# A shifted-window transformer block: fc2 ahead of a transpose, two products on GpSimd, and an interleaved transpose

**Trace summary.** How to read it: one execution, slowest core, us unless ns; L and a number is a source line. 1 busy time by engine, 2 the same in 40 slices (tenths; PEclk the granted TensorE clock), 3 DMA queues, 4 the chain that set the end, 5 groups by cost and what they waited for, 6 DMA issues and landing times.

```text
span 4790.8 us, 211382 instructions
## 1 busy us (share of the span) xinstructions
PE 4294.2 (90%) x88985; PEld 3209.4 (67%) x88985; DVE 3930.6 (82%) x9702; ACT 3063.2 (64%) x4390; POOL 2369.5 (49%) x2336
## 2 busy tenths in 40 slices
PE   3998989989899998999999899999999989899898
PEld 0666666666676666666766666666666666666676
DVE  3787878888888888888888888888887878888886
ACT  0666666666666666666666666666766666666665
POOL 1544544545554554554554455454554545455454
PEclk9999999999999999999999999999999999999999
DMA  1000010010000101001001000100100000100110
GB/s 53 13 26 27 23 27 23 26 26 25 25 23 26 27 23 27 26 23 27 26 23 26 23 26 23 27 26 24 28 24 25 26 26 23 27 26 23 27 26 26
DMA packets 50799, 123.30 MB, mean 26 GB/s; under 512 B 19194, under 2 KB 20314, under 8 KB 49450
## 3 DMA queue, kind: packets, MB, share of 16 engines
q1 hardware_dynamic: 45586, 107.88, 8.4%
q10 hardware_dynamic: 4234, 1.22, 0.1%
HBM read 57.36 MB, written 51.69 MB: 23 GB/s over the span
## 4 chain that ended last, share of the span: by engine, by line
DVE 39%; PE 30%; issue 19%; ACT 9%; ACTq 1%; DVEq 0%; POOL 0%; DMA 0%; POOLq 0%
DVE probs L625 11%; PE GB L877 10%; DVE mneg L634 10%; PE GB L885 9%; PE AT L843 7%; ACT hT L468 5%; DVE stats L611 3%; DVE X L682 3%; ACT L510 3%; DVE by_query L650 2%; PE AT L839 2%; DVE divided L664 2%; DVE oT L670 2%; DVE shift L643 2%; DVE moments L615 2%
## 5 line engine op out<-in xcount | busy, mean ns | idle before, releaser
L503 ACT ACTIVATE probs<-probs 113x784 f32<-113x784 f32 x1024 | 877.8, 857 | 1079.6 <-DVE probs L625 1067.7
L415 POOL TENSOR_TENSOR rstd<-vareps,minus_half 112x7 f32<-112x7 f32 x259 | 389.1, 1502 | 2325.7 <-DVE vareps L618 2325.4
L418 POOL TENSOR_SCALAR xn<-X,moments,rstd 112x128 f32<-112x128 f32 x1813 | 1430.0, 806 | 54.9 <-POOL rstd L415 54.9
L625 DVE TENSOR_TENSOR probs<-AT,bias 113x784 f32<-113x784 f32 x1024 | 949.0, 968 | 299.8 <-PE AT L843 297.6
L634 DVE TENSOR_REDUCE mneg<-AT 113x16 bf16<-113x784 f32 x1028 | 934.6, 950 | 54.4 <-DVE X L682 28.2
L885 PE MATMUL GB<-w,gT 128*112 128x128 f32 x7280 | 917.4, 287 | 33.7 <-ACT hT L468 27.1
L885 PEld LDWEIGHTS GB<-w,gT 128*112 128x112 f32 x7280 | 865.7, 187 | 76.7 <-ACT hT L468 54.1
L877 PE MATMUL GB<-h2T,w 128*128 128x448 f32 (+1 forms) x2080 | 806.8, 523 | 57.2 <-ACT gT L510 56.4
L510 ACT ACTIVATE gT<-GB,bias 128x448 f32<-128x448 f32 (+1 forms) x1040 | 577.6, 587 | 75.6 <-PE GB L877 55.8
L877 PEld LDWEIGHTS GB<-h2T,w 128*128 128x128 f32 x2080 | 371.6, 193 | 339.7 <-ACT gT L510 163.3
L843 PE MATMUL AT<-qs,ks 32*113 32x98 f32 x16384 | 492.4, 255 | 0.0
(11 more groups left out here) (62 smaller groups left out, 5240.5 us busy)
## 6 DMA issues: line engine op xcount, KB each, us to landing
X<-in_x SPq DMA_DIRECT2D x262, 112.0 KB
out_dram<-X SPq DMA_DIRECT2D x256, 112.0 KB
X<-in_x SPq DMA_DIRECT2D x262, 84.0 KB
out_dram<-X SPq DMA_DIRECT2D x256, 84.0 KB
first_hot<-k_hot SPq DMA_DIRECT2D x2, 1200.5 KB
vb<-k_hot SPq DMA_DIRECT2D x2, 384.5 KB
w<-in_L_conv_fc_w ACTq DMA_DIRECT2D x2, 256.0 KB
bias_scratch<-vb SPq DMA_DIRECT2D x2, 150.1 KB, 2.7
```

Of the source, the lines that this page charges most:

```text
L418: last = pool.tensor_scalar(dst[:, t, :], src[:, t, :], moments[i][:, t, 0:1], rstd[i][:, t:t + 1], ALU.subtract, ALU.mult)
L503: nc.scalar.activation(tile, tile, ACT.Exp).then_inc(probs_ready, 1)
L625: dve.tensor_tensor(probs[g % 2][0:ROWS_USED, strips, cols].rearrange("p r (w c) -> p r w c", c=PAIR), AT[0:ROWS_USED, strips, cols].rearr ...
```

**Old kernel.**

| what | value |
|---|---|
| time, median of 3 runs | 4818.58 us (4816.1 to 4831.81) |
| time of the profiled execution | 4792.65 us |
| its span | 4790.8 us |
| TensorE (PE) busy | 4294.2 us, 90% |
| VectorE (DVE) busy | 3930.6 us, 82% |
| ScalarE (ACT) busy | 3063.2 us, 64% |
| GpSimd (POOL) busy | 2369.5 us, 49% |
| VectorE bias add L625, one of two a step | 968 ns |
| VectorE maxima L634, one of two a step | 950 ns |
| VectorE reciprocal L661 / product L664 / transpose back L670 | 325 / 276 / 599 ns |
| ScalarE eviction of the first transpose, L468 | 1042 ns |
| ScalarE eviction of the second transpose, L473 | 670 ns |
| TensorE idle ahead of L781, put down to ACT L468 | 69.2 us |
| GpSimd power L415 (112x7) / one normalised row L418 (112x128) | 1502 / 806 ns |

**Task.**

```python
def ref(x):                                  # all weights left out of the arguments
    h = jnp.roll(layernorm(x) * g1 + b1, shift=(-3, -3), axis=(1, 2))
    hw = windows(h)                          # (-1, 49, 128)
    q, k, v = split_heads(hw @ qkv_w + qkv_b)
    attn = einsum('bhnd,bhmd->bhnm', q * SCALE, k) + bias[None] + MASK
    attn = softmax(attn)                     # over the 49 keys
    ow = einsum('bhnm,bhmd->bhnd', attn, v)  # heads side by side, 128 channels
    h = roll_back(ow @ proj_w + proj_b)
    x = x + h
    m = layernorm(x) * g2 + b2
    return x + gelu(m @ fc1_w + fc1_b) @ fc2_w + fc2_b
```

**Patch.** In step four the second half of fc2 is written ahead of the second transpose (`turn_rows`), and the bank plan follows. The wait for six banks that stood at the end of step four moves into the next step one, in front of fc1 (`wait_past_read`). The two products that divide the heads move from VectorE to GpSimd, between its other work; VectorE makes the reciprocal directly after the transpose out of PV in every step, then takes the maxima, and turns back after them (in step two the residual stands between reciprocal and maxima, as it stood ahead of the maxima before). The first transpose writes its rows interleaved into PSUM, and ScalarE's eviction reads them straight through and writes runs of four or three elements.

```diff
--- before.py
+++ after.py
@@ -119,7 +119,7 @@
 
     hidden = [f"H{c}" for c in range(8)]
     front = ["T0a", "T0b", "Qa", "Qb", "Ka", "Kb", "Va", "Vb", "T1a", "T1b"]
-    unit = [*hidden, "Pa", "Pb", "Qa", "Qb", "Ka", "Kb", "Fa", "Va", "Vb", "T1a", "T1b", "Ta", "Tb", "Fb"]
+    unit = [*hidden, "Pa", "Pb", "Qa", "Qb", "Ka", "Kb", "Fa", "Va", "Vb", "T1a", "T1b", "Fb", "Ta", "Tb"]
     back = [*((0, x) for x in hidden[:4]), (1, "Pa"), (1, "Pb"), *((0, x) for x in hidden[4:]), (0, "Fa"), (0, "Fb"),
             (1, "Ta"), (1, "Tb"), *((1, x) for x in hidden), (1, "Fa"), (1, "Fb")]
 
@@ -269,6 +269,18 @@
             e.wait_ge(signal, value)
             e.sem_inc(passed[e.engine], 1)
 
+        def wait_past_read(e, s, j, names):
+
+            if j:
+                wait_all_read(e, s, [(j - 1, x) for x in names])
+                return
+            latest = {}
+            for b, n in (inside[(UNITS - 1, x)] for x in names):
+                latest[b] = max(n, latest.get(b, 0))
+            for b, n in latest.items():
+                e.wait_ge(gb_free[b], s * n_inside[b] + (n_before[b] + n + 2 - n_inside[b]))
+            e.sem_inc(passed[e.engine], 1)
+
         def wait_all_read(e, s, keys):
 
             latest = {}
@@ -409,15 +421,29 @@
             pool.memset(minus_half[:], -0.5).then_inc(consts_set, 1)
             pool.wait_ge(consts_set, 1)
 
-            def normalise(i, src, dst, n):
+            def divide_heads(group):
+
+                pool.wait_ge(sums_inverted, group + 1)
+                for b in range(2):
+                    pool.tensor_tensor(divided[:, :, b].rearrange("p n (e d) -> p n e d", e=2),
+                                       by_query[:, b, :, 0:PHD].rearrange("p n (e d) -> p n e d", e=2),
+                                       inv[:, b].unsqueeze(3).to_broadcast([128, BLOCKS, 2, HD]),
+                                       ALU.mult).then_inc(heads_divided, 1)
+
+            def inverse_deviation(i, n):
 
                 pool.wait_ge(vareps_done[i], n)
                 pool.tensor_tensor(rstd[i][:], vareps[i][:], minus_half[:], ALU.pow).then_inc(rstd_done[i], 1)
-                wait_apart(pool, rstd_done[i], n)
-                for t in range(WS):
+
+            def normalise(i, src, dst, n, slots):
+
+                if slots[0] == 0:
+                    wait_apart(pool, rstd_done[i], n)
+                for t in slots:
                     last = pool.tensor_scalar(dst[:, t, :], src[:, t, :], moments[i][:, t, 0:1], rstd[i][:, t:t + 1],
                                               ALU.subtract, ALU.mult)
-                last.then_inc(normed[i], 1)
+                if slots[-1] == WS - 1:
+                    last.then_inc(normed[i], 1)
 
             def add_proj_bias(j, n):
                 pool.wait_ge(normed[0], n)
@@ -431,21 +457,33 @@
 
             pool.sem_inc(x_biased, 1)
             pool.sem_inc(x2_biased, 1)
-            normalise(0, X[0], xn1, 1)
+            inverse_deviation(0, 1)
+            normalise(0, X[0], xn1, 1, range(WS))
             pool.wait_ge(weights_in, 16 * N_WEIGHTS)
             pool.wait_ge(bproj_ready, 1)
             add_proj_bias(0, 1)
             wait_filled(pool, 0, ("front", "T0b"))
-            normalise(0, X[1], xn1, 2)
+            inverse_deviation(0, 2)
+            normalise(0, X[1], xn1, 2, range(WS))
             add_proj_bias(1, 2)
             with pool.Fori(0, NS) as s:
                 for j in range(UNITS):
                     nxt, past = (j + 2) % BUFS, (j - 1) % BUFS
-                    normalise(0, X[nxt], xn1, s * UNITS + (j + 3))
-                    add_proj_bias(nxt, s * UNITS + (j + 3))
-                    normalise(1, X2[past], xn2, s * UNITS + (j + 1))
-                    add_fc2_bias(past, s * UNITS + (j + 1))
-            normalise(1, X2[BUFS - 1], xn2, NS * UNITS + 1)
+                    n1, n2, group = s * UNITS + (j + 3), s * UNITS + (j + 1), s * UG + 4 * j
+                    divide_heads(group)
+                    inverse_deviation(0, n1)
+                    normalise(0, X[nxt], xn1, n1, range(3))
+                    divide_heads(group + 1)
+                    normalise(0, X[nxt], xn1, n1, range(3, WS))
+                    add_proj_bias(nxt, n1)
+                    inverse_deviation(1, n2)
+                    divide_heads(group + 2)
+                    normalise(1, X2[past], xn2, n2, range(WS))
+                    divide_heads(group + 3)
+                    add_fc2_bias(past, n2)
+            divide_heads(LAST)
+            inverse_deviation(1, NS * UNITS + 1)
+            normalise(1, X2[BUFS - 1], xn2, NS * UNITS + 1, range(WS))
             add_fc2_bias(BUFS - 1, NS * UNITS + 1)
 
         @block.scalar
@@ -463,8 +501,8 @@
 
                 bank, free = wait_filled(act, s, key)
                 t, n = half * HALVES[0], HALVES[half]
-                dst = hT[:].rearrange("p (w j) -> p j w", j=WS)[:, t:t + n]
-                src = bank[:, 0:n * TOK].rearrange("p (j w) -> p j w", j=n)
+                dst = hT[:].rearrange("p (w j) -> p w j", j=WS)[:, :, t:t + n]
+                src = bank[:, 0:n * TOK].rearrange("p (w j) -> p w j", j=n)
                 nc.scalar.activation(dst, src, ACT.Identity, bias=b1[:, 0:1], scale=g1[:, 0:1]).then_inc(free, 1)
 
             def norm2_out(s, key, half):
@@ -655,16 +693,13 @@
                 last = o[:].rearrange("p j (r w) -> p j r w", w=WIDE)[:, WS - SHIFT:WS, :, WIDE - 1]
                 dve.tensor_copy(last[:, :, 0:2 * WS], last[:, :, 1:]).then_inc(edge_moved, 1)
 
-            def divide_heads(g, group, o):
+            def invert_sums(group):
 
                 dve.wait_ge(pv_read, group + 2)
                 dve.reciprocal(inv[:], by_query[:, :, :, PHD:PHD + 2]).then_inc(sums_inverted, 1)
-                dve.wait_ge(sums_inverted, group + 1)
-                for b in range(2):
-                    dve.tensor_tensor(divided[:, :, b].rearrange("p n (e d) -> p n e d", e=2),
-                                      by_query[:, b, :, 0:PHD].rearrange("p n (e d) -> p n e d", e=2),
-                                      inv[:, b].unsqueeze(3).to_broadcast([128, BLOCKS, 2, HD]),
-                                      ALU.mult).then_inc(heads_divided, 1)
+
+            def turn_back(g, group, o):
+
                 dve.wait_ge(heads_divided, 2 * group + 2)
                 tokens = o[:, :, WIDE:].rearrange("p j (m i w) -> p j i w m", m=2, i=WS)
                 dve.transpose(tokens[:, :, :, 2 * g:2 * g + 2],
@@ -712,16 +747,15 @@
                         dve.wait_ge(pv_full, group + 1)
                         shift_rows((g + 1) % GROUPS, group + 1)
                         turn_heads(group)
-                        if g != 1:
-                            divide_heads((g - 1) % GROUPS, group, oT[(j if g else j - 1) % 2])
+                        invert_sums(group)
                         if g == 1:
                             residual(s, (j,), past, u4 + (j - 1), s * (2 * MOVED) + (STORED + MOVED * ((j - 1) // BUFS)))
                         maxima((g + 2) % GROUPS, group + 2)
+                        turn_back((g - 1) % GROUPS, group, oT[(j if g else j - 1) % 2])
                         if g == 0:
                             dve.wait_ge(x_in[nxt], s * (2 * MOVED) + MOVED * (1 + (j + 2) // BUFS))
                             layernorm_stats(0, X[nxt], u4 + (j + 3))
                         if g == 1:
-                            divide_heads(0, group, oT[j % 2])
                             layernorm_stats(1, X2[past], u4 + (j + 1))
                         if g == 2:
                             dve.wait_ge(x2_biased, u4 + (j + 1))
@@ -730,7 +764,8 @@
                             mlp_out(s, (j,), 1, older)
             dve.wait_ge(pv_full, LAST + 1)
             turn_heads(LAST)
-            divide_heads(3, LAST, oT[1])
+            invert_sums(LAST)
+            turn_back(3, LAST, oT[1])
             residual(0, ("back", 1), 3, NS * UNITS - 1, STORED + MOVED * (2 * NS - 1))
             layernorm_stats(1, X2[3], NS * UNITS + 1)
             dve.wait_ge(x2_biased, NS * UNITS + 1)
@@ -769,7 +804,7 @@
                 for half, x in enumerate("ab"):
                     bank, full = wait_bank(pe, s, (*key[:-1], key[-1] + x))
                     for i in range(HALVES[half]):
-                        last = nc.tensor.transpose(bank[:, i * TOK:(i + 1) * TOK],
+                        last = nc.tensor.transpose(bank[:, i:i + HALVES[half] * TOK:HALVES[half]],
                                                    xn1[:, slot_of(half * HALVES[0] + i), :], perm[half][:])
                     last.then_inc(full, 1)
 
@@ -918,6 +953,7 @@
                         turn_maxima((g + 1) % GROUPS)
                         weigh_values(j if g else j - 1, (g - 1) % GROUPS, group)
                         if g == 0:
+                            wait_past_read(pe, s, j, ("Va", "Vb", "T1a", "T1b", "Ta", "Tb"))
                             fc1(s, (j,), (0, 1))
```

(4 more changed lines are left out.)

**Effect.** Run time went down by 5.5%.

The whole change took 4557.93 us (median of 4 runs, 4556.24 to 4558.42) against 4819.6 us for the kernel before. The ratio is 0.9452 with a 95% interval of 0.9435 to 0.9469: 262 us or 5.5% faster, where 122 us were forecast.

What follows compares the result with a forecast made beforehand. TensorE (90% busy) and VectorE (82%) were taken to gate each other around the change. Step four's 0.7 plus 0.25 made 0.95 us a unit, 122 us in all: 4818.6 - 122 = about 4697 us, likely range 4655 to 4765 us.

Steps and rivals of the forecast that it cites:

- the two stops: Step four: TensorE loses 0.57 us in the second transpose and 0.21 us ahead of fc2, awaiting ScalarE's eviction; both close.
- the maxima would be done in time: Step four: VectorE's maxima end ahead of the eviction, which runs under 2.9 us of fc2 matmul.
- step four gives about 0.7 us: Step four, each unit: the gain of about 0.7 us from closing TensorE's two gaps by putting fc2 first.
- 0.35 us lost in step two: Step two: the 325 ns reciprocal stands before residual and maxima, so step three starts about 0.35 us later.
- 0.6 us won in step three: Step three: the maxima's 0.6 us wait behind division and transpose back goes; TensorE's 0.35 us lateness leaves 0.25 us.
- 0.3 to 0.6 us were estimated: GpSimd: estimated time of one product of 112 columns; two of them fit under the maxima's 1.8 us.
- the case in which they cost as much as the power did: GpSimd products at 1.5 us: the pair outlasts the maxima by about 1 us, time about 4900 us.
- the quicker eviction of the interleaved transpose would lie off the path: ScalarE's eviction hT with short runs may get quicker, but off the path; no gain counted.
- In step one nothing: Step one: ScalarE's GELUs set the pace, so the change gains nothing there.

**Why the prediction was wrong in size.**

**The main cause of the measured outcome is step four.** TensorE stopped twice there for ScalarE's eviction of the first transpose. Putting fc2 in front of the second transpose ended both stops and, with them, a halved TensorE clock behind them. Step four went from 8.70 to 7.51 us at full clock (133 us over 112 of them), and 32 step fours of 10.36 us, 53 us of extra time in the profiled execution, vanished. With fc2 moved ahead of the transpose, its bank plan and wait with it, and nothing else changed, the kernel took 4656.9 us where the kernel before took 4770.8 on the same chip, with a step four of 7.63 us and none at half clock; with the products on GpSimd alone it took 4743.9 us and left step four at 8.70.

**What the two stops wait for, and what ends them, was read rightly.** The prediction said that the two stops would close because the eviction would run under fc2, and that the maxima would be done in time. Both are seen in the whole change: no idle time is left between fc2, the transposes and the next scores, and the maxima end 1.4 us ahead of those.

**The step that failed is the size of that term.** The prediction said "step four gives about 0.7 us", from the idle time ahead of the matmuls, 0.57 and 0.21 us. The gain was 1.19 us in the whole change and 1.07 us with the reordering alone. The stops were larger than those rows say. The weight loads of the same two moments, in the kernel before:

```profile
2406.84 0.30 PEld L781 LDWEIGHTS GB<-ident,xn 112*128 112x128 f32 x3 [0.78 <-ACT hT L468]
...
2407.55 2.67 PEld L885 LDWEIGHTS GB<-w,gT 128*112 128x112 f32 x24 [0.42 <-ACT hT L468]
```

They sat idle for 0.78 and 0.42 us, 1.20 in all, close to what was gained. About 0.1 us of the 1.19 came only with the GpSimd part: the transposes took 0.87 us start to start with the reordering alone and 0.77 in the whole change. The matmul rows count a stop from the end of the last matmul, which the profile models, and that end comes about 0.2 us after the last weight load's; in a stream this tail lies under the next matmul, at a stop it is lost. The kernel with only the interleaved first transpose bears this out: the weight loads' idle time fell by 0.52 us (to 0.68) and step four by 0.53 us (to 8.17). The Trainium skill's TensorE: Matmul & The Clock Gate (Step-by-step: what each phase is for) states that the drain of one matmul overlaps the fill of the next in a stream, and that an isolated one cannot hide it. The trace agrees: the seven transposes took 0.77 us start to start in a stream and 1.89 us with the two stops, 1.12 us more, where the matmul rows show 0.78 us idle.

**A term was missing: the clock.** The prediction took every matmul at full clock, from a step four that had it. In the kernel before, the granted clock fell from 1.00 to 0.50 for 3.4 us at the end of the stops in 32 of 112 step fours, and fc2's 24 matmuls took 4.54 us instead of 2.87. That the stops bring it is shown from two sides: the reordering, which removes them, and the interleaved transpose, which only shortens them from 1.20 to 0.68 us, each left no step four at half clock, while the products on GpSimd, which leave the stops, kept 27. In none of the 32 had TensorE been idle for longer than 0.6 us at a time in that step ahead of the fall. The Trainium skill (TensorE: Matmul & The Clock Gate, A second HAM failure mode: psum-queue depth-cycling) describes such a swing between the two clocks from frequent short idle moments, in another kernel; this trace agrees. Why the clock fell in these 32 step fours and not in the 80 with the same stops is not shown.

The profiled spans differ by 237 us: 133 in step four at full clock, 53 by the clock, 31 in steps two and three, 23 in the steps at the edges of the outer loop, less 3 in step one. The prediction had 90 and 32 us for step four and steps two and three, and the edge steps inside them.

The median of the kernel before, 4819.6 us, lies 27 us above its profiled execution; this remainder has no trace. In 20 further runs its time rose from 4756 us at a mean clock of 0.984 to 4839 us at 0.975. The clock explains only a part of that: a step four at half clock costs 1.66 us and holds 3.41 us at 0.50, so a mean lower by 0.009 is some 25 more of them, an estimated 42 of the 83 us. Another part may be VectorE products held up beside GpSimd's add of the projection bias, each 2.2 us and not 0.27: in the kernel with only the interleaved transpose 16 of them made one execution 27 us longer than the others at the same clock, and the whole change, which has no products on VectorE, repeats within 6 us.

**Steps two and three were right.** The prediction had 0.35 us lost in step two, because the reciprocal stands ahead of the maxima, and 0.6 us won in step three, 32 us in all. The traces show +0.36 and -0.60 us, 31 us. The products on GpSimd alone brought 27 us, a ratio of 0.9943 (0.9929 to 0.9958). A product took 379 ns where 0.3 to 0.6 us were estimated, two of them end under the maxima, and the case in which they cost as much as the power did not come. That the quicker eviction of the interleaved transpose would lie off the path was nearly right beside the reordering (16 us between the two kernels); by itself it gave 101 us, since there the eviction still stands in front of the transpose. "In step one nothing" held for the whole change: 9.16 and 9.19 us.

**One thing is not settled.** The GpSimd part, the two products moved there, is worth 27 us alone and more on top of the other two parts: the profiled spans with and without it are 4554.3 and 4636.5 us, though from two series of runs. Of those 82 us, 35 lie in steps two and three, 11 in step four, and 41 in step one, where the kernel without it has pauses of TensorE's issue (45.5 us in 35 pauses against 11.9 in 21), followed by the halved clock in 10 steps. The pauses are not the output store's doing: with the store held back until after them, a pause of 1.65 us stood there with one DMA packet moving. What shortens them in the whole change stays open.

**What to carry to other kernels.**

Size a stop of TensorE by the idle time of its weight loads or by the distance from start to start, not by the idle time of the matmuls, which leaves out about 0.2 us a stop. Then look at the granted clock behind the stop in many repetitions of the stage, not in one: here one in three or four cost another 1.7 us. When a bank is waited for, put work with a bank that is long free in between; where the order cannot change, a shorter eviction may save most of it, since here the clock stayed up once the stops were 0.68 us and not 1.20. Look too at the longest instances of a short instruction and not only at its mean: a product of 0.27 us that now and then takes 2.2 us was worth 31 us in one execution.

**What the runs showed of the hardware.**

- The granted clock fell by half behind two stops of 0.78 and 0.42 us, with TensorE busy 0.66 of the 0.9 us just before the fall, in some step fours and not in others that look the same; with stops of 0.41 and 0.27 us it never did in 112 step fours.
- ScalarE took 735 ns and not 1042, the mean over 448 and 336 columns, for an eviction when it read PSUM straight through and wrote runs of four or three, and the transposes that write PSUM four or three elements apart took no longer (269 and 268 ns).
- TensorE can pause for 1.0 to 2.2 us amid a row of matmuls without a wait that the profile shows; the pause sits at the same place of the program with the output store moving (0.99 us, 2.19 us) and without it (1.65 us), in step one of the fifth unit in all 16 rounds of the outer loop.
- A VectorE product of 0.27 us that started after GpSimd's add of the projection bias (2.1 us) was held until 0.13 us after the add's end. In the five traces with the products on VectorE, 52 were held so, and each of them started 15 ns or more behind the add's start; 252 ran beside an add and took no more than 1 us, and none of these started more than 19 ns behind it. A shift of some tens of ns decides over 1.9 us.
